# Eight attention groups and a quantized feed-forward layer: late query weights in their own space, output-weight splits one per group, query tiles projected three groups ahead, first weight pairs requested earlier

### What is the reference?

```python
q = rope(x @ wq.T); k = rope(x @ wk.T); v = x @ wv.T         # wq 1024x1024, wk and wv 256x1024
k = repeat(k, 4); v = repeat(v, 4)
scores = einsum("bhqd,bhkd->bhqk", q, k) / sqrt(32)
causal = k_pos <= q_pos
chunk_max = max of the masked scores over chunks of 16 keys
tok_mask = the 8 chunks of each query with the largest chunk_max
allowed = causal & (tok_mask | k_pos < 128 | k_pos > q_pos - 128)
attn = softmax(where(allowed, scores, NEG)) @ v
x = layernorm(x + attn @ wo.T)                                # wo 1024x1024
gate = silu(x @ deq(gate_w)); up = x @ deq(up_w)              # 1024 -> 3584
x = layernorm(x + (gate * up) @ deq(down_w))                  # 3584 -> 1024
# deq(w) = (w - zeros of its 128-row group) * scales of its 128-row group
```

### Which lines change?

- All eight late query weights are split with GpSimd making the low part (before: six by GpSimd, two by VectorE inside group 0), the high parts all by ScalarE before group 0; these weights get a space of their own behind that of the early ones, so that wo's space no longer overlaps them.
- Query tile g+3 is projected in group g: tile 3 in group 0, 4 in 1, up to 7 in group 4.
- The output weights are loaded from the rotation of tile 3 on and split one per group from group 1 (two in group 4, two in groups 6 and 7 together), seven by GpSimd and one by VectorE (before: two per group from group 3's end on, six by GpSimd and two by VectorE).
- The table of zero points and scales is sent back in group 3's time instead of behind all rotations.
- The first four weight pairs are all asked for in group 5, behind `edges(6)`; before, two in group 6 ahead of `edges(7)` and two behind it.
- In group 7 one residual product moves ahead of the values of group 6, the bias is turned behind them, and the passes beside the scores are dealt over seven places instead of six, the first ahead of the scores; four filler matmuls ahead of the first bias go.

```diff
@@ -128,26 +128,27 @@
 ROPES = (("k", 0), ("q", 0), ("q", 1), ("q", 2), ("k", 1)) + tuple(("q", n) for n in range(3, KV_HEADS))
 FIRST_ROPES = 5
 ROPE_AT = {tile: r for r, tile in enumerate(ROPES)}
-FIRST_BANK = {("k", 0): 6, ("q", 0): 5, ("q", 1): 7, ("v", 0): 3, ("v", 1): 4, ("v", 2): 2, ("v", 3): 5, ("q", 2): 7, ("k", 1): 6, ("q", 4): 6}
+FIRST_BANK = {("k", 0): 6, ("q", 0): 5, ("q", 1): 7, ("v", 0): 3, ("v", 1): 4, ("v", 2): 2, ("v", 3): 5, ("q", 2): 7, ("k", 1): 6}
 FIRST_ORDER = (("k", 0), ("q", 0), ("q", 1), ("v", 0), ("v", 1))
 THEN_ORDER = (("v", 2), ("v", 3))
 FILLS_AHEAD = 18
 BESIDE_SCORES, FILLS_BEHIND = (("v", 3), ("q", 2), ("k", 1)), (0, 12, 9, 9, 4, 20)
-W_LATE_BY_POOL = tuple(range(2 * KT, 2 * KT + 6))
+W_LATE_FIRST = 4
 BY_PE = 1
 STACKS = {"k": (0, 0, 1), "q": (0, 1, 0)}
 PICK_AT = {3: ("k", "q")}
 Q_BANK = 5
-AHEAD = 4
-IDLE_FIRST, IDLE_BIAS, IDLE_TURN, IDLE_GROUP = 10, 4, (11, 4), 4
-WO_FROM = 4
-WO_BY_POOL = (1, 2, 3, 4, 5, 7)
+AHEAD = 3
+IDLE_FIRST, IDLE_TURN, IDLE_GROUP = 10, (11, 4), 4
+WO_LOADED_BESIDE = {3: (0, 1), 4: (2, 3), 5: (4,), 6: (5, 6), 7: (7,)}
+WO_BEHIND, WO_WITHIN = {1: 0, 2: 1, 3: 2, 4: 4, 5: 5, 6: 6}, {4: 3, 7: 7}
+WO_BY_POOL = (0, 1, 2, 3, 4, 5, 6)
 WO_BY_DVE = tuple(kt for kt in range(KT) if kt not in WO_BY_POOL)
 OUT_FROM = 5
-OUT_TILES = {5: (0, 1), 6: (2, 3, 4), 7: (5,)}
+OUT_TILES = {5: (0, 1, 2), 6: (3, 4), 7: (5,)}
 RESID_FROM = 2
 RESID_BY_PE = (0, 3)
 
@@ -330,7 +331,16 @@
             piece = piece if dt is F16 else piece.bitcast(dt)
             return piece.rearrange(pattern, **sizes) if pattern else piece
 
-        w16 = [view(w_space, a * KT * QKV, KT * QKV, F16, "p (k n) -> p k n", k=KT) for a in range(2)]
+        early, late = W_AT[2], W_GROUPS[2][1]
+        w16_early = [view(w_space, a * KT * early, KT * early, F16, "p (k n) -> p k n", k=KT) for a in range(2)]
+        w16_late = [view(w_space, (2 * early + a * late) * KT, KT * late, F16, "p (k n) -> p k n", k=KT) for a in range(2)]
+        def w_half(a, kt, cols):
+            if cols.start < early:
+                return w16_early[a][:, kt, cols]
+            return w16_late[a][:, kt, cols.start - early:cols.stop - early]
         wo = [view(w_space, a * KT * HID, KT * HID, F16, "p (k n) -> p k n", k=KT) for a in range(2)]
         sz = sb("sz", [P, 2 * INNER], F16)
         x_in = [view(x_space, s * 2 * SEQ, SEQ, F32) for s in range(X_RING)]
@@ -512,7 +522,7 @@
 
         def projected_beside(g):
 
-            return [("q", n) for n in ((AHEAD - 1, AHEAD) if g == 0 else (g + AHEAD,)) if n < KV_HEADS]
+            return [("q", g + AHEAD)] if g + AHEAD < KV_HEADS else []
 
         def turned_beside(g):
 
@@ -524,12 +534,6 @@
         def wo_low(kt):
 
             return (wo_lo_pool, WO_BY_POOL.index(kt) + 1) if kt in WO_BY_POOL else (wo_lo_dve, WO_BY_DVE.index(kt) + 1)
-        def w_low(n):
-            if n in W_LATE_BY_POOL:
-                return w_lo_pool, W_LATE_BY_POOL.index(n) + 1
-            return w_lo, n + 1 - sum(m < n for m in W_LATE_BY_POOL)
 
         def w_columns(n):
 
@@ -606,16 +610,14 @@
                 if k >= Z_RING:
                     sp.wait_ge(cleared, 2 * (k - Z_RING) + 2)
                 else:
-                    sp.wait_ge(wo_lo_dve, len(WO_BY_DVE))
-                    sp.wait_ge(wo_lo_pool, len(WO_BY_POOL))
+                    sp.wait_ge(*wo_low(KT - Z_RING + k))
                 rows = d["z_rows"][2 * k:2 * k + 2, :].rearrange("i n -> (i n)").unsqueeze(0).broadcast_to([P, 2 * HID])
                 sp.dma_start(z_rows[k % Z_RING], rows).then_inc(z_in[k % Z_RING], 16)
 
             def load_wo(kt):
                 s = kt % WO_RING
                 if kt == 0:
-                    sp.wait_ge(w_lo, W_LOADS - len(W_LATE_BY_POOL))
-                    sp.wait_ge(w_lo_pool, len(W_LATE_BY_POOL))
+                    sp.wait_ge(w_lo_pool, KT)
                 if kt >= WO_RING:
                     last = kt - WO_RING
                     wait(sp, *wo_low(last))
@@ -649,17 +651,12 @@
 
             for r in range(FIRST_ROPES, len(ROPES)):
                 send_out(r)
-                if r == len(ROPES) - 1:
-                    for kt in range(WO_RING, WO_RING + 2):
-                        load_wo(kt)
                 send_in(r)
-                if ROPES[r] in (("q", 4), ("q", 5)):
-                    for kt in range(2):
-                        load_wo(2 * (ROPES[r][1] - 4) + kt)
-            send_sz()
+                for kt in WO_LOADED_BESIDE[ROPES[r][1]]:
+                    load_wo(kt)
+                if ROPES[r] == ("q", 5):
+                    send_sz()
             sp.dma_start(scales[:, :], d["scales"]).then_inc(scales_in, 16)
-            for kt in range(WO_RING + 2, KT):
-                load_wo(kt)
             for k in range(IT // 2):
                 load_zeros(k)
             for h in range(2):
@@ -719,7 +716,7 @@
             def low_w_late(n):
                 pool.wait_ge(w_hi, n + 1)
                 to = w_columns(n)
-                nc.gpsimd.tensor_tensor(w16[1][:, n % KT, to], w_part(n), w16[0][:, n % KT, to], ALU.subtract).then_inc(w_lo_pool, 1)
+                nc.gpsimd.tensor_tensor(w_half(1, n % KT, to), w_part(n), w_half(0, n % KT, to), ALU.subtract).then_inc(w_lo_pool, 1)
 
             def multiply_sz():
                 pool.wait_ge(z_cast, 1)
@@ -738,39 +735,40 @@
             pool.wait_ge(rot_in, 16)
             for r in range(1, FIRST_ROPES - 2):
                 rotate(r)
-            for n in W_LATE_BY_POOL:
+            pool.wait_ge(w_lo, 2 * KT)
+            for n in range(2 * KT, 2 * KT + W_LATE_FIRST):
                 low_w_late(n)
             pool.wait_ge(c16_in, 16)
             edges(0)
             for r in range(FIRST_ROPES - 2, FIRST_ROPES):
                 rotate(r)
+            for n in range(2 * KT + W_LATE_FIRST, W_LOADS):
+                low_w_late(n)
             for g in range(KV_HEADS):
                 for tile in turned_beside(g):
                     rotate(ROPE_AT[tile])
-                for kt in (2 * (g - WO_FROM), 2 * (g - WO_FROM) + 1):
-                    if kt in WO_BY_POOL:
-                        low_wo(kt)
+                if g - 1 in WO_BEHIND:
+                    low_wo(WO_BEHIND[g - 1])
                 if g:
                     low_o(g - 1)
                 if g == 1:
                     multiply_sz()
-                if g == KV_HEADS - 2:
-                    for s in range(2):
-                        pool.wait_ge(wo_loaded[WO_RING - 2 + s], 16 * (KT // WO_RING))
-                    pool.wait_ge(sz_out, 48)
-                    pool.wait_ge(rot_full, len(ROPES) - 1)
-                    for k in range(2):
-                        load_weights(k)
                 if g + 1 < KV_HEADS:
                     edges(g + 1)
                 if g == RESID_FROM + TILES + 1:
                     pool.wait_ge(resid_in, 16 * TILES)
                     part = y[:, TILES - 1, 0:512]
                     nc.gpsimd.tensor_tensor(part, part, wide.broadcast_to([P, 512]), ALU.mult).then_inc(resid_scaled, 1)
-                if g == KV_HEADS - 2:
+                if g in WO_WITHIN and WO_WITHIN[g] in WO_BY_POOL:
+                    low_wo(WO_WITHIN[g])
+                if g == KV_HEADS - AHEAD:
+                    last = len(ROPES) - 1
+                    pool.wait_ge(rope_sent[last % 2], 16 * 3 * sent_out(last))
+                    pool.wait_ge(rot_full, len(ROPES) - 1)
+                    pool.wait_ge(sz_out, 48)
                     pool.wait_ge(rope_ready, len(ROPES))
                     pool.wait_ge(v_ready, BLOCKS)
-                    for k in range(2, FIRST_PAIRS):
+                    for k in range(FIRST_PAIRS):
                         load_weights(k)
             def norm_power(n):
                 pool.wait_ge(var_done, n + 1)
@@ -827,12 +825,12 @@
 
                 kt = n % KT
                 act.wait_ge(w_loaded[n], 16)
-                if n in W_LATE_BY_POOL:
+                if n >= 2 * KT:
                     copy(w_part(n), w_part(n), scale=W_SCALE).then_inc(w_scaled, 1)
-                    act.wait_ge(w_scaled, W_LATE_BY_POOL.index(n) + 1)
-                    copy(w16[0][:, kt, w_columns(n)], w_part(n)).then_inc(w_hi, 1)
+                    act.wait_ge(w_scaled, n - 2 * KT + 1)
+                    copy(w_half(0, kt, w_columns(n)), w_part(n)).then_inc(w_hi, 1)
                     return
-                copy(w16[0][:, kt, w_columns(n)], w_part(n), scale=W_SCALE).then_inc(w_hi, 1)
+                copy(w_half(0, kt, w_columns(n)), w_part(n), scale=W_SCALE).then_inc(w_hi, 1)
 
             for kt in range(KT):
                 s, use = kt % X_RING, kt // X_RING
@@ -853,7 +851,8 @@
                 s = kt % WO_RING
                 stage_ = wo_stage[s]
                 act.wait_ge(wo_loaded[s], 16 * (kt // WO_RING + 1))
-                act.wait_ge(rope_ready, len(ROPES))
+                act.wait_ge(rope_ready, ROPE_AT["q", AHEAD] + 1)
```

(59 more changed lines are left out.)

### What does the profiler show before the change?

One profiled execution on the slowest core, in us unless ns is written; L12 is line 12 of the kernel. 1 busy time (PEld: TensorE's weight loads), 2 busy tenths in 40 slices (PEclk: granted clock), 3 DMA queues, 4 the chain that ended last, 5 costly groups with the idle time before them and its releaser, 6 DMA issues.

```text
span 319.4 us, 7194 instructions; the slowest of 8 cores (311.1 to 319.4 us)
## 1 busy us (share of the span) xinstructions
PE 291.2 (91%) x2704; PEld 225.1 (70%) x2704; DVE 253.9 (80%) x567; ACT 231.1 (72%) x519; POOL 163.6 (51%) x170
## 2 busy tenths in 40 slices
PE   7799798999979889999999999998999979999990
PEld 3467446777646554537988888887888858888880
DVE  2669969989998879857778877887797938888885
ACT  3656916465689982317799989897989849898992
POOL 4005765662477754028229685665475734657323
PEclk9999989999999999999999999999999979999997
DMA  7999622646745829899999999999999999200003
GB/s 189 309 323 304 197 51 66 148 103 189 233 108 129 128 99 174 154 191 180 207 190 183 209 178 200 198 176 207 176 195 188 204 193 213 84 2 0 2 3 131
DMA packets 18643, 51.21 MB, mean 160 GB/s; under 512 B 2264, under 2 KB 9336, under 8 KB 16760
## 3 DMA queue, kind: packets, MB, share of 16 engines
q0 software_dynamic: 2016, 22.02, 39.4%
q1 hardware_dynamic: 16160, 27.41, 31.6%
q10 hardware_dynamic: 432, 1.31, 1.3%
HBM read 69.98 MB, written 2.78 MB: 228 GB/s over the span
## 4 chain that ended last, share of the span: by engine, by line
PE 49%; DMA 27%; DVE 9%; POOL 5%; issue 4%; ACT 3%; SPq 2%; POOLq 0%; DVEq 0%
PE bank L1293 17%; PE bank L1008 11%; DMA x_space<-w 11%; DMA w_in<-z_rows 11%; PE bank L1308 8%; PE bank L1140 4%; DMA w_in<-w_first 3%; DVE w_space L1361 2%; PE bank L1091 2%; PE bank L1121 2%; POOL x_space L690 1%; SPq L563 1%; PE bank L1105 1%; DMA q_stack<-q_turned 1%; PE bank L1277 1%
## 5 line engine op out<-in xcount | busy, mean ns | idle before, releaser
L1571 DVE TENSOR_TENSOR bank<-bank,scales_in_sbuf 128x512 f32<-128x512 f32 x173 | 119.9, 698 | 30.6 <-PE bank L1293 24.5
L969 ACT ACTIVATE bank<-bank,scales_in_sbuf 128x256 f32<-128x256 f32 x318 | 129.2, 444 | 20.8 <-PE bank L1293 8.8
L1293 PE MATMUL bank<-q_stack,w_space 128*128 128x256 f16 x384 | 54.6, 276 | 0.3 <-DMA w_space<-w 0.2
L1008 PE MATMUL bank<-x_space,w_space 128*128 128x256 f16 (+1 forms) x240 | 39.1, 301 | 5.4 <-DVE w_space L1361 5.4
L1293 PEld LDWEIGHTS bank<-q_stack,w_space 128*128 128x128 f16 x384 | 37.5, 99 | 6.0 <-issue 0.4
L793 POOL CAST rope_stage<-k_stack 128x256 f16<-128x256 f32 x28 | 11.1, 396 | 58.8 <-PE bank L1308 43.0
L1293 PE MATMUL bank<-q_stack,x_space 128*128 128x256 f16 x256 | 37.1, 275 | 2.3 <-DMA x_space<-w 2.3
L1008 PEld LDWEIGHTS bank<-x_space,w_space 128*128 128x128 f16 x240 | 22.8, 99 | 18.5 <-issue 6.5
L917 ACT ACTIVATE x_space<-bank 128x512 f32<-128x512 f32 (+2 forms) x48 | 24.6, 524 | 13.6 <-PE bank L1124 8.4
L1293 PEld LDWEIGHTS bank<-q_stack,x_space 128*128 128x128 f16 x256 | 25.0, 98 | 5.9 <-issue 2.6
L690 POOL TENSOR_TENSOR w_space<-w_space,w_in 128x1024 f16<-128x1024 f16 x12 | 25.4, 2117 | 1.3 <-DMA w_in<-z_rows 1.3
(11 more groups left out here) (144 smaller groups left out, 557.4 us busy)
## 6 DMA issues: line engine op xcount, KB each, us to landing
w_space<-w POOLq DMA_DIRECT2D x6, 1536.0 KB, 34.1
w_in<-z_rows SPq DMA_DIRECT2D x14, 512.0 KB, 35.4
x_space<-w POOLq DMA_DIRECT2D x4, 1536.0 KB, 50.1
w_in<-woT SPq DMA_DIRECT2D x8, 512.0 KB, 7.0
slot_space<-w POOLq DMA_DIRECT2D x2, 1536.0 KB, 24.3
turn_space<-w POOLq DMA_DIRECT2D x2, 1536.0 KB, 30.6
x_space<-xT SPq DMA_DIRECT2D x8, 256.0 KB, 8.2
w_in<-w_late SPq DMA_DIRECT2D x8, 256.0 KB, 9.2
```

The source lines that it names most:

```text
L969: last = nc.scalar.activation(part, part, ACT.Copy, scale=by[:, half:half + 1])
L1008: return nc.tensor.matmul(out, lhs(a, kt), rhs(c, kt), start=(begins and kt == 0 and n == 0), stop=(kt == KT - 1 and n == len(PARTS) - 1), ...
L1293: last = nc.tensor.matmul(halves[chain(i)][:, half, :], weights(i)[:, half * HID + g * P:half * HID + (g + 1) * P], x1s[a][:, g, :], start ...
L1571: nc.vector.tensor_tensor(halves[b], halves[b], over_tokens(by), ALU.mult).then_inc(dve_took, 1)
```

### What were the times without the change?

| | before |
|---|---|
| median of 3 runs | 320.99 us (320.66 to 323.16) |
| profiled execution, its own time | 321.3 us |
| its span, the slowest core (core 3) | 319.4 us |
| spans of the eight cores | 312.9, 316.1, 311.9, 319.4, 311.9, 316.8, 314.2, 311.1 us |
| busy: PE, PEld, DVE, ACT, POOL | 291.2, 225.1, 253.9, 231.1, 163.6 us |
| weight pairs (queue q0) | 22.02 MB, 39.4% of 16 engines' span |

### Did it help?

The edit cost 4.4% of the run time.

The changed kernel takes 334.3 us (median of 4 runs, 333.7 to 336.1), the kernel before 320.8 us in the same comparison: ratio 1.0445, 95% interval 1.0397 to 1.0492. It is 4.4% slower where 1.9% faster was forecast. The profiled execution took 334.5 us, with a span of 332.7 us on core 7, the slowest. Executions in which a die ran at a lower clock, or that lie over 1.5% above the fastest of the same kernel, are left out of the ratios and of the times in the table of experiments, so that one kernel there rests on one execution and another on three.

What follows compares the result with a forecast made beforehand. The prediction took the fullest engine to bound each attention group and TensorE the feed-forward layer; gains of 1.5 + 1.6 + 0.7 + 2.2 = 6.0 us gave 315.0 us, within 311.3 to 320.0 us.

Steps and rivals of the forecast that it cites:

- The rival that was named: ScalarE stalls at first output weight before group 2, pairs crowd group 5's transfers: 323.5 us; over 1% slower 0.06.
- ScalarE's relief: Groups 3 to 6: one output weight split per group takes about 2 us off ScalarE, gaining 0.4 us each, 1.6 us.
- Groups 0 and 1: Groups 0 and 1: VectorE loses two late low parts, TensorE one projected tile and four fillers in group 0; gain 1.5 us.
- Group 7's order: Group 7: the new order of work there gains perhaps 0.7 us.
- Waits for weights: Feed-forward layer, slowest core: pairs requested about 10 us sooner mostly remove waits of 2.3 and 1.2 us; gain 2.2 us.

### Why was the prediction wrong?

The forecast was 315.0 us; 334.3 were measured, against 320.8 before. The sum was made of four gains, and none of the costs was in it.

**The main cause.** Two parts of the change cost 9 to 12 us each. One is the projection of query tiles three groups ahead: with it alone taken back to four the changed kernel took 323.5 us (ratio to before 1.0135 instead of 1.0445), and with it put into an otherwise good kernel of 314.2 us (0.9794) the time was 329.5 us (1.0163), of which a part belongs to the table's transfers, placed ahead of the last tile there. The other is the new timetable, one output weight per group from group 1 on, with its loads and the table among the tiles' transfers: with four ahead, going back from it to the old one took 323.5 to 314.2 us (1.0135 to 0.9794). Together they cost 6.6% (1.0445 over 0.9794), and each alone 3.8 and 3.5%, so they nearly add. Against them stand gains that make the kernel without both 2.1% faster than before.

**The step that failed: what a lead is for.** The prediction treated the move from four groups to three as an evening out of TensorE's work. It never asked how long a tile takes from projection to use. A tile projected in group g is rotated at the start of group g+1 by three engines in turn and goes out to DRAM and back; three ahead, it is wanted at the start of group g+2, so all this must fit into one group of 9 to 10 us. The trace of the kernel before already said no. Its SP queue, with groups starting at 68.4, 77.4, 87.1 and 96.5 us:

```profile
71.87 0.53 SPq L570 DMA_DIRECT2D q_turned<-rope_stage  x1
76.81 1.27 SPq L580 DMA_DIRECT2D q_stack<-q_turned  x3
...
82.23 0.53 SPq L570 DMA_DIRECT2D q_turned<-rope_stage  x1
87.07 1.49 SPq L580 DMA_DIRECT2D q_stack<-q_turned  x3
...
91.47 0.52 SPq L570 DMA_DIRECT2D q_turned<-rope_stage  x1
...
94.53 1.37 SPq L580 DMA_DIRECT2D q_stack<-q_turned  x3
```

The first of a tile's three transfers into q_stack was issued 8.4, 9.7 and 7.4 us after the start of its group, the third some 0.8 us behind it, and one needs at least 1.7 us to land (1.7 to 6.7, median 2.4). That is 9.9 to 12.2 us at the least, in groups of 9.0 to 9.7. Four ahead this was hidden by a whole further group, so no wait row showed it. In the changed kernel TensorE waited for tiles 13.4 us on the slowest core, in three waits.

**The rival that was named came true by half, and was priced too low.** The prediction said that ScalarE might reach the first output weight before it has landed, that the weight pairs might crowd the tiles' small transfers, and that the time would then be 323.5 us. ScalarE did stand there, for 5.3 us behind group 1. The pairs crowded no tile: on the slowest core they were asked for at 125.1 us, and the last tile had landed at 119.9. With the split of this weight moved into group 2 the kernel still took 331.4 us, as the next tile was late instead; with the table moved as well, 333.2 us; neither is apart from the changed kernel by its interval. So the stall is one of several things that use up a lead that is too short, and removing them singly gains little.

**ScalarE's relief, 1.6 us in groups 3 to 6: wrong in sign.** Spreading the splits was read from ScalarE's 9.72 busy us of 10. With four ahead and the new timetable group 4 did become 0.6 us shorter than with the old (8.8 against 9.4, median), but groups 3 to 6 together took 40.5 us against 40.0, groups 1 and 2 took 22.2 against 20.2, and the stretch from group 7's start to the first product with weights out of `w_space`, 15.7 us into the feed-forward layer, 49.6 against 45.6. A split inside group 4 made TensorE wait 2.1 us for an exponential, and half clock followed. The 4 us behind group 7's start come from the last split, which now stands inside that group: VectorE stood 6.7 us in it for ScalarE's half, so its work on the scales ended too late for the last normalisation, and TensorE waited 2.4 us for that on each of the eight cores, with the lower clock behind it on most; with the old timetable, three or four ahead, no core has this wait. How the rest divides among the split's places, the loads and the table is not isolated. The prediction also read a rotation more into groups 4 and 5; group 4 has one before and after, and only group 5 gains one.

**Groups 0 and 1, 1.5 us: roughly nothing.** The two late weights left VectorE, but group 0 went only from 11.4 to 11.1 us and group 1 from 10.1 to 11.2 (the eight cores' median) in the kernel without the two costly parts, where tile 3 came up to 2.1 us late; in the changed kernel they took 10.7 and 11.7 us, with a wait for tile 3 on every core. The kernel before had no room there: on its slowest core tile 3 landed at 67.4 us, and TensorE had already waited 0.2 us when it used it at 67.5. Up to group 2 the kernel without the costly parts is 0.6 us ahead of the kernel before and the changed one 0.8 us, though they begin group 0 1.4 and 2.4 us sooner.

**Group 7's order, 0.7 us: about right.** In the kernel without the costly parts groups 5, 6 and 7, up to the first product with weights out of `w_space`, took 66.4 us (10.0, 10.8 and 45.6) against 67.3 before (9.3, 9.3 and 48.7): 0.9 us. Group 5 belongs to the sum, as the change also moves three output passes from group 6 into it.

**Waits for weights, 2.2 us: right that they go, wrong in why and in size.** They went on all cores; the slowest core's feed-forward layer, counted from its first product with weights out of `w_space`, fell from 145.2 to 139.3 us, 5.9 us, more than the 3.7 us of waits for weights in TensorE's rows of that core: its granted clock was at 0.94 between 240 and 260 us, the stretch of the longest wait. Nor did the waits stand on that core alone, as the prediction has it: three others of the kernel before had 4.6, 2.0 and 0.9 us of them. The prediction gave this to the requests for pairs in group 5, which it saw going out 10 us sooner. In the changed kernel they went out later than before, 125.1 us against 116.9 on the slowest cores, and four ahead, where they were 3 to 9 us sooner, they were worth nothing that shows: 313.7 us with them, in one execution, and 314.2 without. It came from a line that the prediction did not discuss, by which each load of zero-point rows waits for one split instead of for all: with this line alone the kernel before became 1.6% faster (318.9 against 324.7 us on that chip).

**The clock.** The prediction had no term for it. While TensorE stood 6.6 us for tile 4, its granted clock fell to a mean of 0.64 over 4 us, and was 0.74 over the 8.5 us behind. So a wait cost more than its own length. In the profiled executions the mean granted clock of the cores is 0.959 to 0.981 in the changed kernel and 0.979 to 0.995 in the kernel before.

**The transfers.** Tile 4 needed 7.4 us to land where the least of such transfers takes 1.7. In the 4 us before it landed the DMA engines were 90% busy with 247 GB/s, and two output weights requested by SP and a block of residual rows requested by ScalarE were on their way. The Trainium skill, page "DMA: Bandwidth & Descriptors", section "Issuing engines are not separate DMA queues", says that transfers of all engines run on the same 16 DMA engines and interleave. The trace agrees: the tile and the residual rows, asked for from two queues, were under way together and landed 0.3 us apart. The output weights are not needed for such a delay. In the kernel with three ahead and the old timetable, where the last of them had landed before, a tile's last transfer still took 6.4 us on the slowest core, beside residual rows alone, and landed 0.2 us behind them. So the residual rows, which the change did not touch, are the nearer suspect; no run moved them, and what share the weights have is open.

### What carries over to other kernels?

Before a lead is shortened, add up the whole path of one item, from its producer to the landing of its last transfer, with the longest transfer seen and not the median, and compare it with the time that the shorter lead leaves; that no wait shows today only says that today's lead is enough. Small transfers that the next stage needs should not stand behind or beside large ones with time to spare, and an engine that works in order should not be sent to data that may not have landed ahead of a short step that others need. When a change has many parts, price each line that waits for "all": one such line here, alone, brought 1.6% of the 2.1% that the change brings without its two costly parts. And where an engine works in order, look at what stands behind a step that is moved: a split of 1.2 us, placed where its input came late, pushed 10 us of other work in front of the last normalisation.

### What did the runs show of the hardware?

A tile's transfer of 64 KB took from 1.7 to 7.4 us to land in one kernel, by what else was under way. After a wait of TensorE of 6.6 us the granted clock stayed low for some time though TensorE was busy: 0.64 of full over 80 to 84 us, 0.74 over 83.5 to 92, with TensorE busy 8.22 of these 8.5 us, and 1.00 from 90 to 100. As a mixture of the two levels, 0.74 over 8.5 us is 4.4 us at the lower one.
